# Graph layers: 22 gathered rows instead of 23, three selected neighbours per half, and the row maximum in one strided reduce

## The diff under test

`FIRST` goes from 23 to 22, so NP goes from 2 to 3 and the number of units per graph (NU) from 4 to 6. The maximum over the rows, before two elementwise steps (23 to 12 to 6 rows) and a reduce over 6 rows, becomes one reduce over all 22. Tables and waits follow: the maximum of tile 1 moves from step (2, 0) to (1, 7), and the two added picks, units and folds get places in layers 2 and 3.

```diff
-FIRST = 23
+FIRST = 22
@@
-    MAXIMA = {(1, 2): 0, (2, 0): 1, (2, 3): 2, (2, 7): 3, (2, 14): 4, (3, 1): 5, (3, 7): 6}
-    ONE_HOTS = {(1, 5): 0, (2, -1): 1, (2, 10): 2, (2, 12): 3}
-    UNIT_MAXIMA = {(2, -1): 0, (3, 0): 3}
+    MAXIMA = {(1, 2): 0, (1, 7): 1, (2, 3): 2, (2, 7): 3, (2, 14): 4, (3, 1): 5, (3, 7): 6}
+    ONE_HOTS = {(1, 5): (0,), (2, -1): (1, 2), (2, 10): (3,), (2, 12): (4,), (3, -1): (5,)}
+    UNIT_MAXIMA = {(2, -1): 0, (3, 0): 4, (3, 1): 5}
@@
-        unit_out = [ps_s[:, 0, :], ps_acc[:, 1, :], ps_s[:, 0, :], ps_s[:, 1, :]]
+        unit_out = [ps_s[:, 0, :], ps_acc[:, 0, :], ps_acc[:, 1, :], ps_s[:, 0, :], ps_s[:, 1, :], ps_s[:, 0, :]]
@@ take_maximum
-                rows = gathered[:, t % SLOTS, :].rearrange("p (k c) -> p k c", k=FIRST)
-                left = FIRST
-                for _ in range(2):
-                    pairs = left // 2
-                    step(nc.vector.tensor_tensor(rows[:, 0:pairs, :], rows[:, 0:pairs, :], rows[:, left - pairs:left, :],
-                                                 ALU.max))
-                    step.settle()
-                    left -= pairs
-                nc.vector.tensor_reduce(agg[:, t % (T // 2), :], rows[:, 0:left, :].rearrange("p k c -> p c k"),
+                nc.vector.tensor_reduce(agg[:, t % (T // 2), :], gathered[:, t % SLOTS, :].rearrange("p (k c) -> p c k", k=FIRST),
                                         AX.X, ALU.max).then_inc(gather_free, 1)
@@ DVE, attention, before the edges
                 if more and layer == 2:
-                    fold(b + 1, NP - 1)
+                    fold(b + 1, 1)
+                    fold(b + 1, 2)
@@ TensorE, attention, before the edge matmuls
                 if more and layer == 2:
                     pe.wait_ge(wh_sb, b * 24 + 16)
-                    unit(b + 1, NP - 1)
+                    unit(b + 1, 1)
+                    unit(b + 1, 2)
                 if more and layer == 3:
-                    unit(b + 1, NP + 1)
+                    unit(b + 1, 4)
+                    pe.wait_ge(unit_used, (b + 1) * NU + 4)
+                    unit(b + 1, 5)
```

More of the change, by code:

```diff
@@ L647, in beside @@
                     fold(b + 1, UNIT_MAXIMA[layer, i])
-                if (layer, i) in ONE_HOTS:
-                    pick(b + 1, ONE_HOTS[layer, i])
+                for u in ONE_HOTS[layer, i] if (layer, i) in ONE_HOTS else []:
+                    pick(b + 1, u)
                 if (layer, i) in MAXIMA:
@@ L1313, in attention @@
                             pe.wait_ge(rank_kept, 2 * (b + 1) * T + 12)
-                            unit(b + 1, NP - 2)
+                            unit(b + 1, 0)
                         else:
@@ L1338, in attention @@
                     if more and g:
-                        pe.wait_ge(unit_used, (b + 1) * NU + NP - 1)
+                        pe.wait_ge(unit_used, (b + 1) * NU + (1 if layer == 2 else 0))
                     spread_s1(g)
@@ L1374, in attention @@
                         pe.wait_ge(acc_used, n - 1)
-                    if more and layer == 2 and i == 1:
-                        pe.wait_ge(unit_used, (b + 1) * NU + NP)
+                    if more and layer == 2 and i < 2:
+                        pe.wait_ge(unit_used, (b + 1) * NU + 2 + i)
                     acc = ps_acc[:, i % 2, 0:2 * HG * D1]
```

## The computation

```python
def _L0_gnn_ref(A, X, W, b):              # X = relu(layernorm(x)), S = 25
    mask = A != 0
    scores = jnp.where(mask, -jnp.arange(N), -inf)
    vals, idx = jax.lax.top_k(scores, S)
    feats = jnp.where((vals > -inf)[..., None], X[idx], -inf)
    agg = feats.max(axis=2)
    agg = jnp.where((degree <= S)[..., None], jnp.maximum(agg, 0.0), agg)
    return relu(concatenate([X, agg], -1) @ W + b)
x = x + _L0_gnn_ref(adj, h, ...)          # h = relu(layernorm(x)), again before each layer
x = x + _L1_gnn_ref(h, adj, ...)          # attention, one head, elu
x = x + _L2_gnn_ref(h, adj, ...)          # attention, four heads
x = x + _L3_gnn_ref(h, adj, ...)          # attention, one head
```

## Where the time went without the edit

| | before |
|---|---|
| measured time, median of 3 | 2313.05 us (2303.61 to 2313.99) |
| profiled execution: its time, its span | 2302.79 us, 2301.1 us |
| TensorE matmuls busy | 1498.1 us (65%), mean granted clock 0.786 |
| DVE busy | 1588.8 us (69%) |
| ScalarE (ACT) busy | 1053.9 us (46%) |
| GpSimd (POOL) busy | 1584.8 us (69%), of which 1472 gathers 1582.3 us, 1075 ns each |
| chain that ended last | PE 35%, DVE 31%, issue 13%, ACT 12%, POOL 5%, DMA 3% |
| the same `take_maximum` step in two successive graphs | starts at 974.14 and 1233.56 us |
| DVE busy from 863 to 1125 us (262 us) | 193.31 us |

### Its profile

How to read it: one execution, slowest core, us unless ns; L and a number is a source line. 1 busy time by engine, 2 the same in 40 slices (tenths; PEclk the granted TensorE clock), 3 DMA queues, 4 the chain that set the end, 5 groups by cost and what they waited for, 6 DMA issues and landing times.

```text
span 2301.1 us, 50800 instructions
## 1 busy us (share of the span) xinstructions
PE 1498.1 (65%) x19639; PEld 1195.9 (52%) x19669; DVE 1588.8 (69%) x4005; ACT 1053.9 (46%) x2129; POOL 1584.8 (69%) x1486
## 2 busy tenths in 40 slices
PE   1314566875768766875768766875768766873676
PEld 1212344764646644764646644754546644762565
DVE  5345468766787668766787668766787668764664
ACT  2321245544475245543475245543474345533463
POOL 3777777777787777777777777777777777772000
PEclk8556768977788768987789778987788778976787
DMA  5665342244322433234323442134312432231000
GB/s 179 188 203 158 78 95 68 45 78 86 87 49 60 89 95 68 42 79 89 86 48 61 88 96 67 42 79 90 86 47 60 86 94 51 44 63 24 1 3 10
DMA packets 104990, 175.96 MB, mean 76 GB/s; under 512 B 27283, under 2 KB 68885, under 8 KB 102677
## 3 DMA queue, kind: packets, MB, share of 16 engines
q0 software_dynamic: 47104, 96.56, 22.5%
q1 hardware_dynamic: 57620, 75.84, 10.0%
HBM read 147.13 MB, written 25.17 MB: 75 GB/s over the span
## 4 chain that ended last, share of the span: by engine, by line
PE 35%; DVE 31%; issue 13%; ACT 12%; POOL 5%; DMA 3%; SPq 1%; DVEq 0%; ACTq 0%; POOLq 0%
PE ps_acc L1389 10%; ACT edges L1025 5%; POOL gathered L438 5%; PE ps_s L1189 4%; DVE edges L668 3%; PE ps_acc L1335 3%; PE ps_acc L1397 3%; PE ps_x L1299 3%; DVE part L744 2%; DVE edges L680 2%; PE ps_s L1214 2%; DMA adj_in<-in_adj_dram 2%; PE ps_acc L1402 2%; ACT cols L1087 2%; DVE top L531 2%
## 5 line engine op out<-in xcount | busy, mean ns | idle before, releaser
L438 POOL DMA_INDIRECT gathered<-h_table,index x1472 | 1582.3, 1075 | 504.2 <-issue 446.2
L1389 PE MATMUL ps_acc<-part,edges 128*128 128x129 bf16 x6144 | 447.8, 237 | 188.9 <-DVE edges L671 188.9
L1389 PEld LDWEIGHTS ps_acc<-part,edges 128*128 128x128 bf16 x6144 | 406.7, 106 | 222.5 <-DVE edges L671 179.7
L1397 PE MATMUL ps_acc<-part,edges 128*128 128x66 bf16 x6144 | 311.7, 198 | 124.5 <-DVE edges L680 115.1
L1087 ACT ACTIVATE cols<-ps_acc,t_neg 128x33 f32<-128x33 f32 (+1 forms) x384 | 126.9, 337 | 560.4 <-PE ps_acc L1389 385.9
L1397 PEld LDWEIGHTS ps_acc<-part,edges 128*128 128x128 bf16 x6144 | 273.9, 101 | 143.8 <-DVE edges L680 85.4
L1402 PE MATMUL ps_acc<-npart,mask 128*128 128x66 bf16 x3072 | 274.1, 201 | 0.0
L1025 ACT ACTIVATE edges<-ps_x,s_steep 128x1024 bf16<-128x1024 f32 x224 | 235.8, 1118 | 54.5 <-PE ps_x L1299 40.7
L560 DVE TENSOR_TENSOR gathered<-gathered 128x1408 f32<-128x1408 f32 (+1 forms) x128 | 164.8, 1288 | 28.3 <-DMA gathered<-h_table,index 26.1
L966 ACT ACTIVATE h<-xc,shift,rstd 128x128 f32<-128x128 f32 x192 | 79.0, 483 | 225.6 <-DVE shift L481 225.1
L1402 PEld LDWEIGHTS ps_acc<-npart,mask 128*128 128x128 bf16 x3072 | 171.0, 101 | 0.0
(11 more groups left out here) (155 smaller groups left out, 2582.5 us busy)
## 6 DMA issues: line engine op xcount, KB each, us to landing
adj_in<-in_adj_dram SPq DMA_DIRECT2D x64, 512.0 KB
gathered<-h_table,index POOLq DMA_INDIRECT x1472
h_table<-edges SPq DMA_DIRECT2D x16, 1024.0 KB, 6.4
edges<-in_x_dram SPq DMA_DIRECT2D x8, 512.0 KB, 7.7
h_plain<-edges SPq DMA_DIRECT2D x32, 128.0 KB, 7.2
x_next<-h_plain SPq DMA_DIRECT2D x8, 512.0 KB, 4.1
h<-h_plain SPq DMA_DIRECT2D x8, 512.0 KB, 4.3
x_next<-in_x_dram SPq DMA_DIRECT2D x8, 512.0 KB
```

The lines of the kernel that those rows point to most:

```text
L438: nc.gpsimd.indirect_dma_start(out=gathered[:, t % SLOTS, k * C:(k + 1) * C], out_offset=None, in_=rows, in_offset=bass.IndirectOffsetOnAx ...
L1389: ins = nc.tensor.matmul(acc[:, side * D1:(side + 1) * D1], edges[:, 2 * side, j, t * P:(t + 1) * P], part[:, k, at:at + D1], start=(j == ...
L1397: nc.tensor.matmul(acc[:, g * 2 * D1:(g + 1) * 2 * D1], edges[:, g0 + g, j, t * P:(t + 1) * P], part[:, k, at:at + 2 * D1], start=(j == g ...
```

## Measured

The kernel now needs 1.7% more time.

The changed kernel takes 2348.27 us (median of 4 runs, 2346.28 to 2349.46), the kernel before 2310.68 us in the same comparison: ratio 1.0166, 95% interval 1.0139 to 1.0193, so 38 us slower. The profiled executions span 2345.3 and 2301.1 us, 44.2 us apart.

What follows compares the result with a forecast made beforehand. The prediction took the loop to be bound by the alternation of TensorE, ScalarE and DVE, with GpSimd close. About 44 us of added DVE work over seven graphs, less 20 us of gather waits, gave 24 us slower: 2337 us, range 2302 to 2370.

Steps and rivals of the forecast that it cites:

- GpSimd does not bound the loop: Loop: 184 gathers take 254 us against 259.4 us per graph; removing 8 gathers, 11 us of GpSimd, buys almost nothing.
- The strided reduce takes 5.0 us: Row maximum on DVE: 2816 elements at 1.73 ns each take an estimated 5.0 us per tile, against 4.06 us before.
- the prediction's rival: Row maximum: 22 rows take only about 3.6 us, DVE gains 0.4 us per tile, total about 2298 us; chance of faster 0.16.
- 6 to 7 us of added DVE work per graph on the path: DVE in the loop: 6 to 7 of 11.6 added us delay each graph; the rest falls into DVE's idle time.
- 11.6 us of added work: DVE per graph: 7.6 us of longer maxima plus about 4 us for two picks and two folds.
- the 0.95 us by which each maximum grows: Row maximum on DVE: one reduce costs 0.95 us more per tile, 7.6 us a graph.
- 20 us come back where DVE waits for gathers: Mostly start and end of the launch: fewer gathers save 20 of the 26.1 us that DVE waits for gathered rows.
- The rest of the sum: Loop: the added DVE work on the path makes about 44 us over seven graphs, before the 20 us saving.
- The added units run while TensorE waits for edges and cost little: Two added units: they run while TensorE waits for edges and cost little; no size given.

## Afterwards

### Why the prediction was right in direction and range, and where it failed

The prediction said 24 us slower, 2337 us, and measured were 38 us and 2348 us, inside its range of 2302 to 2370. The main cause of the slower time is the place of one maximum, the row maximum of tile 1. Moving it from the start of layer 2 to the last step of layer 1 makes the kernel before 1.25% slower by itself (2340.46 against 2309.57 us), and putting it back in the changed kernel takes 2348 us to 2300.43 us, below the kernel before. At the old place DVE soon waits for ScalarE: 2.32 us with the maximum ahead of that wait, and 3.49 to 4.49 us without it. At the new one DVE is already late with a combination on which all of layer 2 hangs, so that its 4.1 us (4.98 us as one pass) stand on the path of every graph. With the move alone, TensorE also runs out of work for 3.29 us there, its granted clock in the next 9 us is 0.61 in place of 1.00, and layer 2 starts another 1.4 us later.

- **GpSimd does not bound the loop: right.** The 11 us that 8 fewer gathers save a graph bought nothing that can be seen in the loop: with the 22 rows and six units alone a graph takes 258.4 us against 258.5. GpSimd's waits for a free buffer rose from 24.8 to 100.5 us in that kernel, and to 177.0 us in the change. The prediction counted these 24.8 us as all that GpSimd waits for DVE. There are two more waits, for lists of sets (`index`), of 33.2 us together, the same before and after.

- **The strided reduce takes 5.0 us: right.** It took 4.98 us, and 3.08 us when it read the same numbers in the order in which they lie. That confirms the price of about 1.7 ns per strided element (1475 ns at 768 elements, 4.98 us at 2816) and refutes the prediction's rival, by which a reduce pays 1.03 ns per element and a fixed amount per output, so that 22 rows take 3.6 us. The Trainium skill, Advanced Engine Details and Errata, SBUF Cachelines, says that an access which goes to another 16-byte line each time pays a penalty; the runs agree, with 4.98 us at a stride of 512 bytes against 3.08 us.

- **6 to 7 us of added DVE work per graph on the path: the size was right, its source was not.** The loop grew by 7.7 us a graph, from 258.5 to 266.2. The prediction had computed 11.6 us of added work (longer maxima, picks, folds) and put about half on the path. It named the moved maximum, but its sum holds only the 0.95 us by which each maximum grows, and not the maximum's own 4.1 us at the new place. Alone, the move costs 7.0 us a graph, the one pass 3.2 us, and the 22 rows with two more units nothing (-0.1 us). Of the 7.0 us, 4.1 are the maximum and 1.4 TensorE's lower clock behind it; the rest of 1.5 us, about as much as the stretch ahead of layer 1 grew, stays open. Together the parts would make 10.1 us, and layer 3 of the change is 3.1 us shorter than before. That the forecast 6 to 7 us lie close to 7.7 is therefore luck: the term left out and what layer 3 gave back are not in its sum. The step that failed is this term of the sum: the moved maximum stands in it as if the move were free, with nothing for the new place beyond the added 0.95 us. The trace before already showed that DVE starts the last combination of layer 1 without idle time ahead of it (at 1139.62 us), and the trace after shows the gap left at the start of layer 2 (4.49 us).

- **20 us come back where DVE waits for gathers: the mis-sized term.** The waits did vanish. At graph 0 the stretch from the first to the second half of the first layer shrank from 26.1 to 15.1 us, and at graph 7 from 24.0 to 13.5. But the launch reached graph 0 at 280.0 us in place of 266.2. With the 22 rows and two more units alone it was 276.7 us, and with the one pass alone 269.1. Ahead of the loop the units of graph 0 run one after another, with folds some 5.2 us apart (243.64 and 248.82 us), and the last fold started at 248.82 us in place of 235.37. So about 4 us were left of the 20: +13.8 - 11.0 at the start and -7.1 at the last graph. The gain at the last graph is hardly one of fewer gathers. With 23 rows and the maximum moved, the same stretch fell to 12.7 us, while with 22 rows in a loop that was no slower it was still 21.0. So it goes with the slower loop, in which GpSimd has more time to get ahead. The rest of the sum held, with 48 us over seven graphs (38.8 in graphs 1 to 5, 4.7 in graph 6, and 4.9 in graph 0, which is its -6.1 without the 11.0 of the wait) against 44 forecast. This missing gain of 16 us explains most of the distance from the forecast 24 us to the measured 38.

- **The added units run while TensorE waits for edges and cost little: right in the loop**, where layer 3 even became shorter, and wrong ahead of it: with the 22 rows and the units alone the launch reached graph 0 10.5 us later.

### What to carry to other kernels

When work is moved on an engine that executes in order, reckon two things in the estimate: what the new place costs, in full if the next instruction there already starts without idle time, and what the old place gives back, which is nothing if a gap opens there. Look also at the engine that waits for the late one: here TensorE's granted clock was lower after the added wait, and 1.4 us came on top of 4.1. Test a bundle of changes one table entry at a time. Here the entry that looked like housekeeping cost 45 us, while the rest of the bundle was 0.3% faster than before.
At this size (2816 numbers per partition, 512 bytes apart) a strided fp32 reduce over SBUF costs 1.6 times one that reads in order, so halving with elementwise passes first pays (4.1 against 5.2 us for 23 rows), though a saving of 1.1 us in each of eight maxima moved the whole by only 3.2 us a graph.

### What the hardware showed that was not expected

With six units instead of four, TensorE's granted clock in layer 3 is higher. The stretch of layer 3 in the kernel before, with the columns stretch, length, busy us of PE, PEld, DVE, ACT and POOL with their instructions, granted clock, DMA share and GB/s:

```profile
989.60:1055.50 65.90, 48.36 (x546) 41.45 (x545) 43.15 (x89) 28.38 (x46) 50.66 (x51) 0.83 0.43 83
```

With the 22 rows and six units alone:

```profile
988.90:1054.70 65.80, 51.56 (x570) 41.22 (x569) 43.47 (x89) 28.48 (x46) 51.06 (x49) 0.89 0.36 83
```

The same with the one pass:

```profile
992.00:1055.50 63.50, 49.52 (x570) 39.60 (x569) 45.53 (x85) 28.40 (x46) 48.84 (x49) 0.93 0.42 86
```

The added unit stands at the start of layer 3, where TensorE had waited for edges. In graph 3, the first 21.0 us of the layer have PE busy 12.41 us at a granted clock of 0.79 before, and the first 20.4 us have 16.67 us at 0.92 with the added unit and one pass. A group of 16 matmuls further on (`ps_s<-w_sb,hT`) takes 3.25 us before and 2.05 us in the change, where the stretch has a granted clock of 0.96. Layer 3 gives back up to 3 us of what the other layers lose. In the kernel before, with one pass alone, the clock there stays at 0.80 to 0.83 and nothing is given back. That the clock is what shortens layer 3 is an inference from these rows: with the 22 rows and six units alone it is 0.89, and the stretch keeps its 65.0 us, with 3.2 us more PE busy time. Why the clock rises from 0.89 to 0.93 when only the maximum gets longer stays open; no run here separates it.
